# Fetch order, 32 + 8 row copies and an earlier turn of the maxima in a two-layer transformer kernel

**Profiler page.** One profiled execution on the slowest core, in us unless ns is written; L12 is line 12 of the kernel. 1 busy time (PEld: TensorE's weight loads), 2 busy tenths in 40 slices (PEclk: granted clock), 3 DMA queues, 4 the chain that ended last, 5 costly groups with the idle time before them and its releaser, 6 DMA issues. The chain is left out here.

```text
span 528.0 us, 7095 instructions
## 1 busy us (share of the span) xinstructions
PE 442.2 (84%) x2276; PEld 263.1 (50%) x2276; DVE 375.4 (71%) x1054; ACT 256.3 (49%) x359; POOL 192.6 (36%) x265
## 2 busy tenths in 40 slices
PE   1989853685919998999999999998997779889996
PEld 1565531343414554555545555454553557468764
DVE  6889965694517886788878877786897557756642
ACT  1412131022517777687777877764768141333210
POOL 0836745651305544554456543563231100000000
PEclk9957866556778999999999999998999789869999
DMA  9615798456176767676677776782101300000001
GB/s 212 163 40 174 249 283 281 139 125 160 34 180 168 197 193 192 170 198 190 204 193 202 181 196 190 187 213 85 41 24 41 109 1 0 2 0 21 20 1 40
DMA packets 31652, 69.95 MB, mean 132 GB/s; under 512 B 7224, under 2 KB 14328, under 8 KB 27776
## 3 DMA queue, kind: packets, MB, share of 16 engines
q1 hardware_dynamic: 29552, 68.51, 46.9%
q10 hardware_dynamic: 2064, 1.00, 0.9%
HBM read 17.78 MB, written 19.92 MB: 71 GB/s over the span
## 5 line engine op out<-in xcount | busy, mean ns | idle before, releaser
L852 ACT ACTIVATE probs<-st_ps 128x1024 f32<-128x1024 f32 x192 | 153.1, 826 | 64.8 <-PE st_ps L1024 59.2
L1005 PE MATMUL bank<-k_st,q_st 120*128 120x512 f32 (+3 forms) x384 | 140.3, 420 | 20.7 <-DVE causal_sb L902 13.1
L915 DVE CUSTOM_DVE_ANT_0 bank<-bank,causal_sb 128x256 f32<-128x256 f32 (+3 forms) x256 | 122.7, 506 | 34.0 <-PE bank L1005 34.0
L1024 PE MATMUL st_ps<-q_st,k_st 122*128 122x512 f32 (+3 forms) x384 | 109.9, 371 | 24.2 <-ACT probs L852 15.2
L1005 PEld LDWEIGHTS bank<-k_st,q_st 120*128 120x128 f32 x384 | 74.9, 204 | 106.5 <-DVE mx_part L915 54.2
L919 DVE TENSOR_REDUCE mx_part<-bank 128x1 f32<-128x512 f32 x128 | 87.6, 685 | 32.9 <-PE bank L1005 32.6
L1045 PE MATMUL bank<-probs,v_st 128*16 128x512 f32 (+3 forms) x768 | 89.9, 517 | 0.6 <-ACT av L858 0.6
L822 POOL TENSOR_SCALAR_AFFINE_SELECT probs<-probs 128x256 f32<-128x256 f32 (+1 forms) x128 | 56.1, 456 | 91.8 <-ACT probs L852 91.7
L1024 PEld LDWEIGHTS st_ps<-q_st,k_st 122*128 122x128 f32 x384 | 63.8, 195 | 38.8 <-ACT probs L852 23.0
L166 POOL TENSOR_TENSOR raw<-raw,xnT2r 80x512 fp32r<-80x512 f32 x32 | 40.0, 1283 | 12.4 <-ACT xnT2r L158 12.4
L158 ACT ACTIVATE xnT2r<-num 80x1024 fp32r<-80x1024 f32 x16 | 16.7, 1051 | 48.1 <-DMA num<-parts 48.1
(11 more groups left out here) (185 smaller groups left out, 528.4 us busy)
## 6 DMA issues: line engine op xcount, KB each, us to landing
q_st<-xnT2r SPq DMA_DIRECT2D x32, 320.0 KB
k_st<-xnT2r SPq DMA_DIRECT2D x32, 320.0 KB
parts<-with_cos SPq DMA_DIRECT2D x32, 256.0 KB, 4.0
attended<-av SPq DMA_DIRECT2D x32, 256.0 KB, 6.4
num<-parts SPq DMA_DIRECT2D x8, 640.0 KB, 9.7
raw<-parts SPq DMA_DIRECT2D x8, 640.0 KB, 9.6
q_st<-num SPq DMA_DIRECT2D x8, 320.0 KB
k_st<-num SPq DMA_DIRECT2D x8, 320.0 KB
```

Source lines behind the costliest of these rows:

```text
L852: nc.scalar.activation(probs[:, m % NPT, :, 0:w], st_ps[m % 2][:, :, 0:w], ACT.Exp, scale=SCALE).then_inc(s_ex, 1)
L915: nc.vector.tensor_tensor_reduce(out=ps[:, 0:n], in0=ps[:, 0:n], in1=causal_sb[:, TB - n:TB], scale=1.0, scalar=NEG, op0=ALU.add, op1=ALU. ...
L1005: nc.tensor.matmul(s_ps[e % SRING][:, 0:n], q_st[k % RING][0:SR, h, t * P:(t + 1) * P], k_st[k % RING][0:SR, h, c * TB:c * TB + n], start= ...
L1024: ins = nc.tensor.matmul(st_ps[m % 2][:, h, 0:w], k_st[k % RING][0:SM, h, kb * P:(kb + 1) * P], q_st[k % RING][0:SM, h, q0:q0 + w], start= ...
```

**Timings so far.**

| what | value |
|---|---|
| median of three runs | 527.15 us |
| profiled execution: time, span | 529.73 us, 528.0 us |
| mean granted TensorE clock | 0.879 of full speed |
| TensorE (PE) busy | 442.2 us, 84% |
| TensorE busy from 170 to 410 us | 226.9 of 240 us |
| VectorE (DVE) busy | 375.4 us, 71% |
| ScalarE (ACT) busy | 256.3 us, 49% |
| GpSimd (POOL) busy | 192.6 us, 36% |
| DMA queue of SyncE (q1) | 68.51 MB, 46.9% of 16 engines' span |

**Task.**

```python
q = concatenate([q_content, q_rope], -1)      # (2, 16, 1024, 40)
k = concatenate([k_content, k_rope], -1)
scores = einsum('bhqd,bhkd->bhqk', q, k) * scale
scores = where(causal, scores, -inf)
attn = softmax(scores, -1)
out = einsum('bhqk,bhkd->bhqd', attn, v) @ W_o
...
x = x + attention(xn) + expert_choice_ffn(xn)
xn = layernorm(x)
x = x + linear_attention(xn) + mixture_of_experts(xn)
```

**Change tried.** The fetch of the next raw halves is issued before the copies of the rounded halves, where it came after them. Each copy of 40 rows becomes one of 32 rows and one of 8, with the semaphore counts doubled. The turned maxima take entry 2 of their ring of entries, where they took 4, and ScalarE issues their rows at item 4 in place of 5.

```diff
-ROWS_AT = 5
+ROWS_AT = 4
...
-TURN_POS = 4
+TURN_POS = 2
...
         def load_raw(sp, g):
             if g >= 2:
-                sp.wait_ge(s_ldl[(g - 2) % RING], 32 * ((g - 2) // RING + 1))
+                sp.wait_ge(s_ldl[(g - 2) % RING], 64 * ((g - 2) // RING + 1))
...
             sp.wait_ge(s_hi, 2 * g + 2)
             for dst, row, first in ((q_st, 0, 0), (k_st, 0, QK), (q_st, QK, 0), (k_st, 2 * QK, QK)):
-                sp.dma_start(dst[r][row:row + QK, :, :].bitcast(F32),
-                             halves_hi[first:first + QK, :, :].bitcast(F32)).then_inc(s_ldh[r], 16)
+                for x, many in ((0, 32), (32, QK - 32)):
+                    sp.dma_start(dst[r][row + x:row + x + many, :, :].bitcast(F32),
+                                 halves_hi[first + x:first + x + many, :, :].bitcast(F32)).then_inc(s_ldh[r], 16)
...
             for dst, row, first in ((q_st, 2 * QK, 0), (k_st, QK, QK)):
-                sp.dma_start(dst[r][row:row + QK, :, :].bitcast(F32),
-                             raw[g % 2][first:first + QK, :, :]).then_inc(s_ldl[r], 16)
+                for x, many in ((0, 32), (32, QK - 32)):
+                    sp.dma_start(dst[r][row + x:row + x + many, :, :].bitcast(F32),
+                                 raw[g % 2][first + x:first + x + many, :, :]).then_inc(s_ldl[r], 16)
...
                 stack_hi(sp, 1)
                 stack_lo(sp, 1)
                 load_raw(sp, 2)
                 for r in range(1, RING):
                     ones_rows(sp, r)
+                load_raw(sp, 3)
                 stack_hi(sp, 2)
-                load_raw(sp, 3)
                 stack_lo(sp, 2)

                 def pair(g):
                     if g == 0:
+                        load_raw(sp, 4)
                         stack_hi(sp, 3)
-                        load_raw(sp, 4)
...
+                        if qb == 0 and g + 5 < NG:
+                            load_raw(sp, g + 5)
                         if qb == 0 and g + 4 < NG:
                             stack_hi(sp, g + 4)
-                        if qb == 0 and g + 5 < NG:
-                            load_raw(sp, g + 5)
```

More of the change, by code:

```diff
@@ L155, in split_hi @@
                 if g:
-                    act.wait_ge(s_ldh[(g - 1) % RING], 64 * ((g - 1) // RING + 1))
+                    act.wait_ge(s_ldh[(g - 1) % RING], 128 * ((g - 1) // RING + 1))
                     act.wait_ge(s_lo, 4 * g)
@@ L642, in turned @@
             if b == 0:
-                act.wait_ge(s_ldh[(NG - 1) % RING], 64 * RING)
+                act.wait_ge(s_ldh[(NG - 1) % RING], 128 * RING)
             for n in range(2):
@@ L784, in _ @@
                     sp.wait_ge(s_av[qb], 16 * (NG // 2) + 16)
-                sp.wait_ge(s_ldl[2], 32 * RING)
+                sp.wait_ge(s_ldl[2], 64 * RING)
                 load_attended(sp, 0)
@@ L1001, in scores @@
                     if i == 0:
-                        pe.wait_ge(s_ldh[k % RING], 64 * (u + k // RING + 1))
-                        pe.wait_ge(s_ldl[k % RING], 32 * (u + k // RING + 1))
+                        pe.wait_ge(s_ldh[k % RING], 128 * (u + k // RING + 1))
+                        pe.wait_ge(s_ldl[k % RING], 64 * (u + k // RING + 1))
                     bank_free(e)
```

**Outcome.** Change in run time: +2.3%.

The changed kernel takes 540.07 us (median of 4 runs, 538.51 to 542.04), the kernel before 527.88 us in the same runs: a ratio of 1.0234 (95% interval 1.0192 to 1.0275), slower by about 12 us. The prediction was 520.8 us. The profiled execution has a span of 536.8 us against 528.0.

What follows compares the result with a forecast made beforehand. TensorE was taken to bound the attention stage from 170 to 410 us, so only its idle time, about 13 us, could be won. The terms 6 + 1.5 - 1 gave 6.5 us saved: 520.8 us, between 514 and 527.

Steps and rivals of the forecast that it cites:

- the queue still fits: SyncE's queue, attention stage: twelve issues take 9 to 13 us of a 15.7 us pair; later high copies charged 1 us.
- Twelve copies in place of six: SyncE's queue, each pair: issues rise from 5.9 us to 9 to 13, copies end 2 to 4 us later; charged 1 us.
- The first term: TensorE's wait for rows of the turned maxima, attention stage: rows go out before the low copies, winning 5 to 7 of 9.0 us.
- The second term: ScalarE's 4.9 us wait for fetched halves, attention stage: fetching before the high copies removes it; 1 to 2 us counted.
- The way to the other side: Twelve issues fill SyncE's queue, high halves land late, TensorE loses 0.6 us net in 16 pairs: about 537 us; slower: 0.12.

**Why the prediction was wrong.**

The prediction gave 520.8 us, faster by 6.4 (its terms add up to 6.5), and the kernel became slower by 12 us. Its view of what bounds the kernel, TensorE with idle times that a late DMA causes, held. It failed at the price of the DMA part: it booked the earlier fetch and the 32 + 8 copies together as a gain of 0.5 us (1.5 - 1), and these two without the early turn took 1.0250 of the time, a loss of about 13 us. The turn brought less than was counted.

In what follows the fetch is `load_raw`, which SyncE issues for the raw halves; the high copies and the low copies are those of the high and low halves into `q_st` and `k_st` (`stack_hi`, `stack_lo`), in the same queue; the rows are the two rows of maxima that ScalarE's queue writes to `q_st`.

- **The step that failed: "the queue still fits", a charge of 1 us for it, with a fetch that goes out at about 208.5 us as if SyncE were free.** SyncE was not free. A fetch put ahead of the high copies comes behind the low copies whose buffer it overwrites, so the queue stands until they have landed: 41.6 us of SyncE's waits in the attention stage, on a kind of wait that the kernel before didn't show. No later DMA of the queue can pass. In one pair ScalarE had rounded the halves at 224.32 us, and their copies went out at 225.96; before the change 208.34 and 208.42. So the high copies start 1.6 us late instead of 0.1. The prediction had them landed 12.5 us after the fetch went out (208.5 to 221); measured in the changed kernel is a median of 14.82 us. The issues themselves did fit: those of one pair took 9.0 us (219.03 to 222.07 and 225.96 to 231.96), the lower end of the 9 to 13 that were forecast. The pair that they had to fit in takes 16.66 us in this stretch of the kernel before, not 15.7.
- **The main cause of the slow-down is this wait on the landing in SyncE's queue, together with copies of 32 and 8 rows.** With a third buffer for the fetched halves, which takes the wait away and leaves the rest of the change, the kernel took 521.66 us (0.9931 of the time before, interval 0.9883 to 0.9979) in place of 540.07. With the fetch order put back and copies and turn kept it took 523.58 us (0.9952), with copies of 40 rows and order and turn kept 527.04 us (1.0002). With order and copies but without the turn it took 542.57 us (1.0250). So the loss needs both the order and the copies, and of the order it needs the wait.
- **The prediction added up parts that don't add.** The order alone gave 0.9962, the 32 + 8 copies alone 0.9888, their product is 0.985; together they gave 1.0250. From the fetch until the last high copy had landed, in the pairs from 170 to 330 us where ScalarE waited for it, it took a median of 13.36 us in 9 pairs with the order alone and 14.82 us in 7 pairs with the whole change.
- **How the time reaches TensorE.** In the pair of the first point the rows of the maxima were issued at 234.41 us, and the last high copy had landed only at 239.62, so both were on their way at once. TensorE waited 13.4 us for rows with the change, 9.0 before, 0.9 with the third buffer. That is 4.4 us of the 12; no run assigns the rest to one wait. ScalarE's wait for the high copies to land, 26.5 us, looks like the cause in the profile and isn't: with a second buffer for the high halves this wait was gone, and the kernel still took 539.73 us (1.0186, interval 1.0100 to 1.0273).
- **Twelve copies in place of six were booked as a cost, and are the one clear gain of the three parts.** Alone they took the kernel to 521.97 us (0.9888, interval 0.9851 to 0.9925). Two copies of 32 and 8 rows were issued in about 1.23 us where the queue was free, one of 40 rows in 0.74, so the estimate of the issue time was fair; what was not seen is that with these copies alone a fetch lands in 6.6 to 6.7 us instead of 9.7. The Trainium skill, "DMA: Bandwidth & Descriptors", section "Why a DMA increments its semaphore by 16 and not by 1", states that a copy from SyncE's or ScalarE's queue runs on the largest number of DMA engines up to 16 that divides the outer sizes of both source and destination, and on the lowest-numbered ones. An estimate worked out from this: 40 rows would run on 10 engines with 4 rows each, 32 on 16 with 2 each and 8 on 8 with 1 each, so the engine with most to do has 3 rows in place of 4 ahead of the next fetch, and the copies alone come out as a gain. The faster landing and the 521.97 us agree with that; which engines carried a copy is not seen in any trace here.
- **The first term, 5 to 7 us from the early turn, was half right.** Alone it cut TensorE's wait for the rows from 9.0 to 3.9 us, within the 5 to 7 that were forecast. It gave nothing that the time shows (1.0023, interval 0.9981 to 1.0065); in place of that wait TensorE waited for VectorE: 4.2 us for the combined maxima, and 16.8 us in place of 5.2 for a bank that another reduction held. The prediction asked only who waits for the rows of the turn, and not what the turn itself waits for. Its reason, that the rows would then go out before the low copies, was also not the one: they did so before the change (201.81 against 202.56 us), and with the turn alone they landed no sooner after their issue (median 3.7 us, before 3.3). That they are issued earlier in the pair is what is left; no run tests this by itself.
- **The second term, 1 to 2 us from the earlier fetch, came out in size and not in its wait.** The order alone took 0.9962 of the time (interval 0.9925 to 0.9999), about 2 us. But ScalarE's wait did not go: from 130 to 410 us it was 20.2 us in 10 waits for fetched halves before, and with the order alone 22.0 us in 11 waits for high copies. Where the 2 us come from is not shown.
- **The way to the other side was named but not believed.** It said that late high halves would hold up TensorE by 0.6 us in each of 16 pairs more than it gains, 537 us, at a chance of 0.12. The measured loss is 1.12 us a pair (17.78 against 16.66) in the stretch with the fetches. Its reason was twelve issues that fill the queue; what happened is a queue that stands still. So a time near its 537 us came about in another way than it described.

What stays open: why the same stop of the queue costs nothing with copies of 40 rows. The order alone has SyncE waiting 50.6 us for landings, more than the 41.6 of the whole change. That the shorter stretch from the fetch to the last landing (13.36 against 14.82 us), or the room left in the engines (a DMA share of 0.68 against 0.86 from 210 to 250 us), makes the difference is argued from these numbers, and no run varied either alone.

**What to carry to other kernels.**

Before a transfer is moved forward in a queue, look at what it waits for: a transfer behind a wait on a landing stops everything after it in that queue, and another buffer was the remedy here (540.07 us with two buffers, 521.66 with three). Two changes to the same queue are to be measured together, since an earlier fetch and smaller copies, 0.9962 and 0.9888 of the time alone, became 1.0250. And the longest new wait of a profile may be only where the delay shows; take it away alone, as here with a second buffer, before it is called the cause.

**What the runs showed of the hardware.**

- The same 68.51 MB on one queue took 46.9% of the engines' time as copies of 40 rows (span 528.0 us). As copies of 32 and 8 rows it took 54.3% in a slower kernel (the whole change, 536.8 us) and 54.5% and 56.3% in faster ones (the copies alone, 522.1 us, and the whole change with a third buffer, 518.7 us). The share of the packets' time is thus no measure of how long the kernel waits for them.
- A wait on a semaphore in the issuing queue holds back the DMAs behind it although the data for these is ready (1.6 us in the pair of the first point above). The Trainium skill, "DMA: Bandwidth & Descriptors", section "Anatomy of one DMA — SWDGE (gpsimd) path", says that DMA engines don't wait on semaphores and that every wait is made on the issuing sequencer before dispatch. SyncE's 41.6 us of waits ahead of the fetch agree.
- From 170 to 330 us the rows of the maxima, 8 KB each and issued at the same item, landed 2.2 to 5.6 us after issue in the whole change with a third buffer (median 3.0) and 2.3 to 7.9 us in the whole change (median 4.0). The Trainium skill, the same page, section "Issuing engines are not separate DMA queues", says that DMAs of all issuing engines share the same 16 DMA engines and interleave; rows from ScalarE's queue that wait behind SyncE's copies agree with it.
